# A graph layer's first groups reordered: v, M's sums, W's sums and the turned loads

## The diff under test

On TensorE group 0's fourth v tile moves ahead of M's product, wq's turning is divided in two, two of 16 idle products go, and group 0's logits run with the chunk as the outer loop, each chunk after its own part of z. The first loads are one semaphore a tile, and tile 2's is divided between two queues. ScalarE and VectorE take tile 0's split earlier; VectorE turns group 1's halves and splits the fourth v ahead of M's low parts; M's sums are split later among z's parts, W's last two sums in group 1's rest, and group 3's halves are turned after group 2's first sum. GpSimd waits for all of M's sums to be added, then makes group 1's low parts and all four sums of x in a row. The loads of group 3's turned x and of group 2's adjacency move ahead of the wait for W's sums.

```diff
--- before.py
+++ after.py
@@ -107,7 +107,7 @@
         x_quads_loaded = sem("x_quads_loaded")
         adj_loaded = [sem("adj_loaded0"), sem("adj_loaded1")]
 
-        x_tile1_loaded, x_tiles23_loaded, x_tile0_loaded = sem("x_tile1_loaded"), sem("x_tiles23_loaded"), sem("x_tile0_loaded")
+        x_tile_loaded = [sem(f"x_tile_loaded{r}") for r in range(R)]
         w_loaded = [sem(f"w_loaded{h}") for h in range(2)]
         wq_loaded = [sem(f"wq_loaded{h}") for h in range(2)]
         wk_loaded = [sem(f"wk_loaded{j}") for j in range(4)]
@@ -230,8 +230,10 @@
         def two_rows(flat):
             return flat.rearrange("p (j n) -> p j n", n=W)
 
-        FIRST_UNITS = ((1, 0), (1, 1), (2, 0), (2, 1), (3, 0), (3, 1), (1, 2), (2, 2), (3, 2), (1, 3), (2, 3), (3, 3))
-        TURN_WQ_AFTER = (3, 2)
+        FIRST_UNITS = ((1, 0), (1, 1), (2, 0), (2, 1), (3, 0), (3, 1), (1, 2), (2, 2), (3, 2), (0, 0), (0, 1),
+                       (0, 2), (1, 3), (2, 3), (3, 3), (0, 3))
+
+        TURN_WQ_AFTER = {(0, 0): (0, 1), (0, 1): (2, 3)}
 
 
 
@@ -243,10 +245,10 @@
         m_banks = [raw_logits[:, 0:2].rearrange("p r s n -> p (r s n)"),
                    raw_logits[:, 2:4].rearrange("p r s n -> p (r s n)"), attended[0][:], attended[1][:]]
 
-        def load_tiles(queue, quadrants, first, last, loaded):
-            blocks_of = slice(first * C, (last + 1) * C)
+        def load_tile(queue, quadrants, r):
+            blocks_of = slice(r * C, (r + 1) * C)
             for q in quadrants:
-                queue.dma_start(x_quads[q * Q:(q + 1) * Q, blocks_of], x_cols[0, q, :, blocks_of]).then_inc(loaded, 16)
+                queue.dma_start(x_quads[q * Q:(q + 1) * Q, blocks_of], x_cols[0, q, :, blocks_of]).then_inc(x_tile_loaded[r], 16)
 
         def load_w(queue, quadrants, h):
             for q in quadrants:
@@ -255,8 +257,9 @@
 
         def load_front(queue, quadrants):
 
-            load_tiles(queue, quadrants, 1, 1, x_tile1_loaded)
+            load_tile(queue, quadrants, 1)
             load_w(queue, quadrants, 0)
+            load_tile(queue, quadrants, 2)
 
         def turned_wq(j):
 
@@ -318,10 +321,10 @@
                 sp.sem_inc(stored[slot], 16)
 
             load_front(sp, (0, 1))
-            load_tiles(sp, range(C), 2, 3, x_tiles23_loaded)
+            load_tile(sp, range(C), 3)
             load_w(sp, range(C), 1)
             load_quads(wk_quads[:, 0:C], wk_cols[0], wk_loaded[0])
-            load_tiles(sp, range(C), 0, 0, x_tile0_loaded)
+            load_tile(sp, range(C), 0)
             for h in range(2):
                 sp.dma_start(wq_raw[:, h * H:(h + 1) * H], wq_rows[:, h * H:(h + 1) * H]).then_inc(wq_loaded[h], 16)
             for j in range(1, C):
@@ -334,10 +337,10 @@
             sp.wait_ge(wq_turned, C)
             load_rows(0)
             load_turned(1)
+            load_turned(2)
+            load_adj(2)
             sp.wait_ge(w_sums_low, 4)
             load_rows(1)
-            load_turned(2)
-            load_adj(2)
             for g in range(1, G):
                 if g + 2 < G:
                     load_adj(g + 2)
@@ -387,8 +390,8 @@
                                        last=H - 1, goes_on=True)
                 mm.then_inc(z_done, 1)
 
-            def v_tile(slot, r, banks=V_BANK):
-                split_product(two_rows(product[banks[r]][:]), lambda c, s: xT[:, slot, c, s, r * P:(r + 1) * P],
+            def v_tile(slot, r):
+                split_product(two_rows(product[V_BANK[r]][:]), lambda c, s: xT[:, slot, c, s, r * P:(r + 1) * P],
                               w_rows_of).then_inc(v_ready, 1)
 
             def v_product(g, slot, k):
@@ -404,13 +407,23 @@
                                        chunks=range(H), starts=k in (1, 2, 5) and i == 0, last=H - 1, goes_on=True)
                 mm.then_inc(v_done, 1)
 
-            def logits_of(g, slot, first=False, tiles=range(R)):
+            def first_logits():
+
+
+                pe.wait_ge(m_kept, H)
+                for c in range(C):
+                    pe.wait_ge(first_z_low, c + 1)
+                    for r in range(R):
+                        rows = slice(r * P, (r + 1) * P)
+                        nc.tensor.matmul(raw_logits[:, r], zT[:, c, HIGH, rows], xT[:, 0, c, :, rows],
+                                         start=(c == 0 and r % H == 0), stop=False, skip_group_check=True)
+                        mm = nc.tensor.matmul(raw_logits[:, r, HIGH], zT[:, c, LOW, rows], xT[:, 0, c, HIGH, rows],
+                                              start=False, stop=(c == C - 1), skip_group_check=True)
+                mm.then_inc(logits_ready, 1)
+
+            def logits_of(g, slot, tiles=range(R)):
                 for r in tiles:
-                    if first and r == 0:
-                        pe.wait_ge(first_z_low, C)
-
-                        pe.wait_ge(m_kept, H)
-                    elif not first and r % H == 0:
+                    if r % H == 0:
 
                         pe.wait_ge(z_low, 2 * (g - 1) + r // H + 1)
                         pe.wait_ge(z_low_pool, 2 * (g - 1) + r // H + 1)
@@ -472,10 +485,10 @@
                                      blocks[:, HIGH].rearrange("p r n -> p (r n)"), start=True, stop=True)
 
             pe.wait_ge(blocks_cleared, 1)
-            idle_products(16)
+            idle_products(14)
             for r, c in FIRST_UNITS:
                 if c == 0:
-                    pe.wait_ge(tile_low, r)
+                    pe.wait_ge(tile_low, FIRST_TILES.index(r) + 1)
                 if c < H:
                     pe.wait_ge(w_low, c + 1)
                 else:
@@ -484,16 +497,15 @@
                                    w_rows_of, chunks=[c])
                 if c == C - 1:
                     mm.then_inc(v_ready, 1)
-                if (r, c) == TURN_WQ_AFTER:
+                if (r, c) in TURN_WQ_AFTER:
                     pe.wait_ge(identity_ready, 2)
-                    for j in range(C):
+                    for j in TURN_WQ_AFTER[r, c]:
                         turn_wq(j)
             pe.wait_ge(wq_low, C)
             for j in range(C):
                 pe.wait_ge(wk_low, j + 1)
                 split_product(m_banks[j], lambda c, s: wkT[:, c, s, j * P:(j + 1) * P],
                               lambda c, s: wqT[:, c, s, :]).then_inc(m_ready, 1)
-            pe.wait_ge(tile_low, R)
 
             def first_left(c, i, s):
 
@@ -501,18 +513,16 @@
                 return m_split[:, block, c % H, s, (i % H) * P:(i % H + 1) * P]
 
             def first_step():
+
+                pe.wait_ge(v_low, R)
                 for i in range(C):
-                    if i > 0:
-                        pe.wait_ge(v_low, i)
                     for c in range(C):
                         if i == 0:
                             pe.wait_ge(m_low, c + 1)
                         mm = split_product(product[i][:], lambda c, s: first_left(c, i, s),
                                            lambda c, s: xT[:, 0, c, s, :], chunks=[c])
                     mm.then_inc(first_z_ready, 1)
-                pe.wait_ge(first_z_low, 1)
-                v_tile(0, 0, FIRST_V_BANK)
-                logits_of(0, 0, first=True)
+                first_logits()
 
             def step(g, half, slot, first=False, second=False, third=False, last=False):
                 if first:
@@ -694,20 +704,22 @@
             tile_part(3, 2)
             w_part(2)
             w_part(3)
-            for n in range(3):
-                w_sum_part(n)
+            tile_part(0, 3)
+            w_sum_part(0)
+            w_sum_part(1)
             wq_part(0)
             wk_part(0)
-            for j in range(1, C):
-                wq_part(j)
+            wq_part(1)
+            w_sum_part(2)
+            wq_part(2)
+            wq_part(3)
             v_part(0, FIRST_TILES[0], 0)
             w_sum_part(3)
             wk_part(1)
-            v_part(0, FIRST_TILES[1], 1)
-            v_part(0, FIRST_TILES[2], 2)
+            for n in range(1, R):
+                v_part(0, FIRST_TILES[n], n)
             wk_part(2)
             wk_part(3)
-            tile_part(0, 3)
             for j in range(H):
                 m_part(j)
                 keep_m(j)
@@ -733,18 +745,17 @@
                                        probs[t * N:(t + 1) * N]).then_inc(blocks_high, 1)
 
                 if first:
-                    m_sums_part(0)
-                    first_z_part(0)
-                    m_sums_part(1)
-                    first_z_part(1)
-                    first_z_part(2)
+
                     turn_part(0)
                     turn_part(1)
-                    first_z_part(3)
-                    v_part(g, FIRST_TILES[3], 3)
+                    first_z_part(0)
+                    m_sums_part(0)
+                    m_sums_part(1)
+                    for i in range(1, C):
+                        first_z_part(i)
                     t_parts(T_ORDER[0:2])
                     keep(g + 1, 0, 1)
```

(68 more changed lines are left out.)

## What the kernel has to compute

```python
output = einsum('bni,io->bno', x, weight)
q = einsum('bni,io->bno', x, wq)
k = einsum('bni,io->bno', x, wk)
alpha = einsum('bno,bmo->bnm', q, k)
alpha = maximum(alpha, 0.0) * (adj != 0)
alpha = softmax(alpha, axis=1)
return layernorm(x + einsum('bnm,bmo->bno', alpha, output), axis=-1)
```

## The kernel as it stood

| | before |
|---|---|
| time, median of 3 | 461.99 us (461.84 to 462.0) |
| profiled execution | 462.2 us, span 460.2 us |
| TensorE busy | 449.6 us (98%) |
| TensorE weight loads | 429.3 us (93%) |
| VectorE busy | 336.9 us (73%) |
| ScalarE busy | 263.1 us (57%) |
| GpSimd busy | 327.2 us (71%) |
| share of TensorE in the chain that ended last | 92% |

### One profiled run, no edit

One profiled execution on the slowest core, in us unless ns is written; L12 is line 12 of the kernel. 1 busy time (PEld: TensorE's weight loads), 2 busy tenths in 40 slices (PEclk: granted clock), 3 DMA queues, 4 the chain that ended last, 5 costly groups with the idle time before them and its releaser, 6 DMA issues.

```text
span 460.2 us, 9293 instructions
## 1 busy us (share of the span) xinstructions
PE 449.6 (98%) x3343; PEld 429.3 (93%) x3343; DVE 336.9 (73%) x618; ACT 263.1 (57%) x443; POOL 327.2 (71%) x292
## 2 busy tenths in 40 slices
PE   7999999999999999999999999999999999999994
PEld 5788998999999999999999999999999999999983
DVE  4889798767768677676877677677667767765676
ACT  4645444766573746657374756648375664837352
POOL 1203979788879697787959778796977878797213
PEclk9999999999999999999999999999999999999998
DMA  8943341586270736427082633608173450502204
GB/s 203 249 119 78 107 90 27 144 220 209 49 230 10 189 100 147 139 61 218 6 213 72 177 108 76 205 5 240 44 182 103 89 195 1 180 4 93 91 1 183
DMA packets 72806, 55.88 MB, mean 121 GB/s; under 512 B 20560, under 2 KB 55376, under 8 KB 72784
## 3 DMA queue, kind: packets, MB, share of 16 engines
q1 hardware_dynamic: 72336, 55.20, 43.6%
q10 hardware_dynamic: 448, 0.39, 0.3%
HBM read 38.80 MB, written 16.78 MB: 121 GB/s over the span
## 4 chain that ended last, share of the span: by engine, by line
PE 92%; POOL 3%; SPq 2%; DMA 1%; DVE 0%; ACT 0%; issue 0%; POOLq 0%; DVEq 0%
PE product L366 60%; PE attended L366 9%; PE attended L456 9%; PE raw_logits L419 9%; PE raw_logits L421 3%; DMA x_sb<-in_L_gnn_wq 1%; PE raw_logits L366 1%; POOL xT L1259 1%; SPq L249 1%; POOL t_raw L1306 1%; SPq L253 1%; SPq L286 0%; PE attended L439 0%; POOL t_split L1310 0%; PE attended L464 0%
## 5 line engine op out<-in xcount | busy, mean ns | idle before, releaser
L1259 POOL TENSOR_TENSOR xT<-halfT,xT 128x1024 fp32r<-128x1024 f32 x30 | 72.1, 2430 | 62.1 <-ACT xT L602 62.1
L366 PE MATMUL product<-w_split,xT 128*128 128x256 f32 (+1 forms) x624 | 98.1, 307 | 1.2 <-DVE xT L865 1.2
L1310 POOL TENSOR_TENSOR t_split<-t_raw,t_split 128x512 fp32r<-128x512 f32 x60 | 77.2, 1299 | 29.1 <-ACT t_split L660 29.1
L366 PEld LDWEIGHTS product<-w_split,xT 128*128 128x128 f32 x624 | 86.1, 190 | 6.9 <-DVE xT L865 1.6
L366 PE MATMUL product<-t_split,m_split 128*128 128x256 f32 x720 | 91.2, 283 | 0.5 <-POOL t_split L1310 0.5
L366 PEld LDWEIGHTS product<-t_split,m_split 128*128 128x128 f32 x720 | 89.4, 192 | 1.9 <-issue 0.6
L366 PE MATMUL product<-xT,m_split 128*128 128x256 f32 (+1 forms) x588 | 80.7, 292 | 0.0
L366 PEld LDWEIGHTS product<-xT,m_split 128*128 128x128 f32 x588 | 76.9, 191 | 3.2
L981 DVE TENSOR_TENSOR x_sb<-attended,x_sb 128x512 f32<-128x512 f32 x60 | 39.7, 683 | 34.2 <-PE attended L456 34.0
L419 PE MATMUL raw_logits<-xT,zT 128*128 128x256 f32 x256 | 61.0, 329 | 0.0
L421 PE MATMUL raw_logits<-xT,zT 128*128 128x128 f32 x256 | 57.0, 223 | 0.0
(11 more groups left out here) (106 smaller groups left out, 722.7 us busy)
## 6 DMA issues: line engine op xcount, KB each, us to landing
x_sb<-in_x SPq DMA_DIRECT2D x16, 1024.0 KB, 5.0
x_quads<-in_x SPq DMA_DIRECT2D x60, 256.0 KB, 4.5
out<-x_sb SPq DMA_DIRECT2D x15, 1024.0 KB, 4.5
adj_sb<-in_adj SPq DMA_DIRECT2D x128, 16.0 KB, 1.8
t_raw<-in_L_gnn_wk SPq DMA_DIRECT2D x16, 64.0 KB, 3.7
x_sb<-in_L_gnn_wq SPq DMA_DIRECT2D x2, 512.0 KB, 5.7
out<-x_sb SPq DMA_DIRECT2D x4, 256.0 KB, 2.0
x_sb<-in_L_gnn_weight SPq DMA_DIRECT2D x6, 128.0 KB, 4.0
```

The costliest lines, as they stand in the source:

```text
L366: mm = nc.tensor.matmul(bank, stationary(c, s), moving(c, t), start=(starts and c == 0 and s == t), stop=(c == last and s == LOW), skip_gr ...
L1259: nc.gpsimd.tensor_tensor(xT[:, slot, h * H:(h + 1) * H, LOW, :], halfT[:, h], xT[:, slot, h * H:(h + 1) * H, HIGH, :].bitcast(F32), ALU.s ...
L1310: nc.gpsimd.tensor_tensor(t_split[:, i, :, LOW, :], t_raw[:, i], t_split[:, i, :, HIGH, :].bitcast(F32), ALU.subtract).then_inc(t_low, 1)
```

## Expected

The prediction took TensorE, busy 98% of the span, as the bound. From 462.0 us it took 0.9 for waits saved at the front and added 0.5 for new wait behind: about 461.5 us, range 460.0 to 463.2.

## On the chip

Change in run time: -0.18%.

The changed kernel took 461.37 us (median of 22 runs, 460.85 to 461.88), the kernel before 462.11 us (22 runs, 461.67 to 463.49): ratio 0.9982, 95% interval 0.9976 to 0.9989. That is 0.74 us by the medians. The profiled execution spans 459.5 us against 460.2 us.

The account below looks back on a forecast made before the run.

Parts of the forecast that it names:

- 0.9 us gained at the front: TensorE's waits ahead of group 1's products: gains of 0.3, 0.7 and 0.5 us, less 0.4 and 0.2 us, net about -0.9 us.
- losses of 0.6 us that it counted at the front: Ahead of group 1's products: 0.4 us for z's first product waiting, 0.2 us returned by VectorE's mask chain.
- v's fourth tile now stands where TensorE waited for wq: Ahead of M's product: the extra v tile covers the wait for wq's second half, 0.7 us saved.
- Tile 2 earlier, 0.3 us less wait: At the first loads: tile 2 arrives and turns earlier, perhaps 0.3 us less of TensorE's 1.2 us wait for x's low part.
- M's low parts late, 0.4 us lost: VectorE's added turning and splitting ahead of M's low parts makes z's first product wait up to 0.9 us; 0.4 taken.
- The 0.5 us at the first split sum goes, 0.2 us come back in the mask chain: GpSimd's sums start some 3 us earlier, ending a 0.5 us wait; W's or M's sums delay VectorE's mask chain, returning 0.2.
- The cost behind it: W's last two splits in group 1's mask chain delay turning group 3's halves and product 7's copy: 0.5 us, 1.4 possible.

## Looking back

### Why the prediction was right in its sum, and where its steps were not

The prediction said 461.5 us, with 0.9 us gained at the front and 0.5 us lost behind it (its own terms add up to 461.6). The changed kernel took 461.37 us. In the traces the two terms were 1.29 and 0.61 us. That the time came so near is in part luck: losses of 0.6 us that it counted at the front did not come, and neither did some 0.5 us of its gains there.

**The main cause of the gain** is that v's fourth tile now stands where TensorE waited for wq. The prediction put 0.7 us on it, and it measured about 0.9. From the turning of wq's second half to M's product TensorE takes 4.48 us in the changed kernel and 5.86 us, with that tile counted, in the kernel before, so 1.38 us of its work has moved ahead of the wait; the turning itself starts 0.52 us later (17.96 against 17.44 us), which leaves 0.86 us. With wq turned in one go again, so that the tile comes behind it, the kernel took 462.31 us, as long as the kernel before on that chip (462.35 us), and the trace showed waits for wq of 0.6 and 0.2 us and again 5.86 us. This holds only while the loads keep up: with all of tile 2 loaded from SyncE's queue the kernel took 462.39 us, since tile 0 and wq were issued 0.99 us later than in the changed kernel and were waited for.

**Tile 2 earlier, 0.3 us less wait**: the wait did shrink, from 1.2 to 0.9 us in the trace (1.05 us in a second one), but it is not what moved M's product. The products of tile 2 started between 9.79 and 10.64 us in six traces with the change's loads, against 10.46 us before, and followed W's first half: ScalarE's cast of it started at 5.78 to 6.58 us, 4.0 to 4.2 us ahead of them. The trace with the latest start of all still had M's product 0.90 us ahead of the kernel before, and one that was 0.66 us ahead at tile 2 had it 0.86 us ahead, as it then waited for tile 0 and for wq. The second queue pays by what stands behind tile 2 in SyncE's queue. The Trainium skill, "DMA: Bandwidth & Descriptors", section "Rules for kernel authors", says that several issuing engines share the same DMA engines and only save issue time. The traces agree: four issues take 1.85 us, two fewer of them brought the rest 0.99 us forward, and tile 2 itself no sooner. The prediction also left out what the change does to that queue: with its separate loads for tiles 2 and 3, SyncE issues tile 0 and wq 0.79 us later than the kernel before (11.29 against 10.50 us for wq).

**M's low parts late, 0.4 us lost**: nothing was lost. z started 10.88 us after the start of M's product, which is 48 matmuls, in both kernels. VectorE ended the last low part at 34.83 us, and TensorE needed it only after nine matmuls of z, near 35.4 us (an estimate, at 0.23 us each). The step counted VectorE's added work and not those nine matmuls; and ahead of that last low part VectorE still waited 0.47 us for ScalarE.

**The 0.5 us at the first split sum goes, 0.2 us come back in the mask chain** (VectorE's masking and softmax of the logits): 0.33 us came in, and the mask chain took nothing, with 24.85 us from the first split sum's product to group 2's z in both kernels. The missing part is the change's own: GpSimd waits for M's summed blocks before it makes group 1's low parts and sums. Without that wait the kernel took 460.78 us, and TensorE went from group 1's z to the product of the first split sum in 2.92 instead of 3.22 us. The wait does keep VectorE's sums short (0.42 us each, and up to 2.62 us without it). But VectorE had room, and TensorE kept its pace (25.41 us from M's product to group 1's z, 25.40 with the wait). The Trainium skill, "SBUF — State Buffer", section "Who interferes with whom", says that a two-input instruction of VectorE with both inputs in SBUF contends with GpSimd's reads, and that the one that starts later waits for the other to end. The traces agree: the three sums that grew had both inputs in SBUF and began beside GpSimd instructions of 2.62, 2.60 and 1.47 us, and each ended 0.3 us after that instruction; those with one input in PSUM stayed at 0.41 and 0.42 us.

**The cost behind it: right in size, wrong in place.** The prediction had W's splits push the turning of group 3's halves, and ScalarE's copy of group 2's product 7 come too late, with 0.6 us of slack. W's two splits took 2.38 us and not 3, and the copy ended at 84.47 us, just as TensorE wanted it (84.52 us): 0.13 us were lost there. The other 0.48 us were lost 16 us later, at two v products of group 2, through GpSimd. The late turning lets GpSimd's row of work start late, the row has no gap in which to catch up (14.28 us, 14.30 us before), and its last result, the shift of the normalisation, stands ahead of a copy in ScalarE's order that TensorE needs. With the turning alone put back, the kernel took 460.85 us and TensorE needed 23.71 instead of 24.22 us from group 2's z to the first of those v products. I had followed the chain to the first place where it meets TensorE, and it met it again.

With both taken out, the turning's new place and GpSimd's wait, the kernel took 459.8 us, against 461.48 us for the changed kernel on the same chip; 1.07 us of that are found in its trace at those places, and 0.59 us were there ahead of them, at M's product, where the code is the same.

Left open: what the kernel would take with W's splits elsewhere. The turning back in place is enough to remove the loss, so their share of it was not separated. Nor was v's fourth tile run in its new place with tiles 2 and 3 loaded in four issues, as the kernel before has them, where wq is issued 0.79 us earlier. And the 0.1 us that TensorE gained in group 0's logits (0.86 us of lead at M's product, 0.96 at group 1's z) was in no term and was not traced.

### What to carry to other kernels

When an engine is full, a wait for a load is best filled with work that is due anyway; check that the loads behind still come in time, since the queue's order moves the wait to the next load. When a helper engine is delayed, don't stop at the first place where its result is used: follow a row of work that has no gaps to its last result, and ask what stands behind that in program order. And a wait put in to keep two engines out of each other's way is worth its price only if the slowed engine was on the path.

### What was not expected of the hardware

The landing of the same first loads differs between executions of the same code by 0.8 us and more: ScalarE's cast of W's first half started at 5.78, 5.80, 6.12, 6.25, 6.47 and 6.58 us in the six traces that load in the changed order. The second half of wq, issued at 11.8 us, landed 4.9 to 6.9 us later. M's product, in the five of them that have its order of products too, started between 21.81 and 23.27 us, earliest where wq took 4.9 us and latest where it took 6.9. A gain of 0.3 us at the front can't be read from one pair of traces; distances between two later places, which repeat within 0.03 us in the two traces of the changed kernel, can.
